# Later places for the token scatters and for the second load of expert weights

**Profile.** The page is one execution under the profiler, slowest core; times in us unless marked ns, Lnnn a source line. Parts: engine busy times, 40 slices in busy tenths (PEclk is TensorE's granted clock), DMA queues, the critical chain, the costliest instruction groups (busy, mean ns, idle before and its releaser), DMA issues.

```text
span 740.5 us, 14275 instructions
## 1 busy us (share of the span) xinstructions
PE 589.6 (80%) x4045; PEld 474.4 (64%) x4045; DVE 482.5 (65%) x1462; ACT 379.0 (51%) x1107; POOL 374.0 (51%) x526
## 2 busy tenths in 40 slices
PE   1588899999979938969997797876159999899930
PEld 1478787877757827757875575554048878688820
DVE  1646667867996725788665784367537776455587
ACT  1012556667746625764566844463226666566620
POOL 6767846483642627774235412530715555455550
PEclk9999999999989978997999977897569999999965
DMA  8989999999999953410024429646535555455688
GB/s 279 208 224 335 335 334 334 332 321 322 306 332 316 314 179 96 131 58 29 31 80 145 122 89 401 217 133 252 166 101 152 158 164 161 139 156 160 193 282 286
DMA packets 135740, 155.02 MB, mean 209 GB/s; under 512 B 15248, under 2 KB 124944, under 8 KB 135408
## 3 DMA queue, kind: packets, MB, share of 16 engines
q1 hardware_dynamic: 113312, 109.92, 51.2%
q10 hardware_dynamic: 14720, 23.20, 9.1%
q0 software_dynamic: 7632, 20.98, 7.7%
HBM read 53.92 MB, written 100.28 MB: 208 GB/s over the span
## 4 chain that ended last, share of the span: by engine, by line
PE 41%; SPq 31%; DMA 8%; DVE 8%; issue 6%; ACT 3%; ACTq 1%; POOL 1%; DVEq 0%; POOLq 0%
SPq L1359 28%; PE ps L605 11%; PE pS L578 6%; PE pc L557 3%; DMA stage<-in_pad 3%; DMA expert_rows<-stage 3%; DMA work<-y_rows 2%; PE pS L537 2%; SPq L1342 2%; PE ps L478 2%; PE ps L523 1%; PE po L597 1%; PE po L508 1%; DVE xs L1048 1%; PE ps L348 1%
## 5 line engine op out<-in xcount | busy, mean ns | idle before, releaser
L1332 POOL DMA_INDIRECT y_rows<-tk,work x95 | 94.0, 990 | 85.3 <-ACT tk L1240 77.1
L557 PE MATMUL pc<-arena,tk 128*128 128x128 f32 x768 | 109.2, 295 | 15.7 <-DVE arena L773 8.4
L557 PEld LDWEIGHTS pc<-arena,tk 128*128 128x128 f32 x768 | 97.4, 203 | 28.4 <-DVE arena L773 14.5
L1308 POOL TENSOR_TENSOR arena<-arena 128x512 f32<-128x512 f32 x64 | 90.5, 1431 | 18.8 <-ACT arena L1108 18.6
L605 PE MATMUL ps<-arena,work 128*128 x380 | 99.6, 385 | 0.4 <-ACT work L1235 0.4
L1322 POOL DMA_INDIRECT expert_rows<-stage,ixl x64 | 63.9, 998 | 38.5 <-issue 17.7
L985 DVE TENSOR_SCALAR work<-ps 128x256 f32<-128x256 f32 x95 | 40.2, 423 | 59.2 <-PE ps L605 57.4
L1173 ACT ACTIVATE work<-pS,work 128x128 f32<-128x128 f32 x256 | 72.5, 370 | 10.0 <-issue 7.4
L605 PEld LDWEIGHTS ps<-arena,work 128*128 128x128 f32 x380 | 65.8, 193 | 6.2 <-issue 1.0
L791 DVE TENSOR_REDUCE work<-pS 128x4 f32<-128x512 f32 x64 | 43.9, 686 | 33.0 <-PE pS L537 30.4
L578 PE MATMUL pS<-arena,tk 128*128 x190 | 59.7, 396 | 4.7 <-ACT tk L1230 3.7
(11 more groups left out here) (271 smaller groups left out, 1389.5 us busy)
## 6 DMA issues: line engine op xcount, KB each, us to landing
expert_rows<-stage SPq DMA_DIRECT2D x32, 2080.0 KB, 21.6
work<-expert_rows SPq DMA_DIRECT2D x95, 130.0 KB
arena<-in_w ACTq DMA_DIRECT2D x8, 1536.0 KB
stage<-xn_rows SPq DMA_DIRECT2D x64, 130.0 KB
xn_rows<-xnD ACTq DMA_DIRECT2D x16, 512.0 KB
work<-y_rows SPq DMA_DIRECT2D x16, 512.0 KB, 5.8
tk<-in_tk SPq DMA_DIRECT2D x1, 2048.0 KB, 9.3
out<-xs SPq DMA_DIRECT2D x16, 128.0 KB, 3.3
```

The lines of the kernel that those rows point to most:

```text
L557: i = pe.matmul(pv, tk[:, h, 128 * d:128 * d + 128], kvv[:, ci, :, :].rearrange("p b (i h j) -> p (b i) h j", i=8, h=8)[:, :, hl, :], star ...
L1308: pool.tensor_tensor(kv[kk % 4][:, c, half, :].rearrange("p (i h j) -> p i h j", h=8, i=8), i0, i1, ALU.mult).then_inc(s_kv, 1)
L1332: pool.indirect_dma_start(out=Yr, out_offset=bass.IndirectOffsetOnAxis(ap=xg[n % NX][:, 256:257].bitcast(U32), axis=0), in_=y[n % 4], in_o ...
```

**Old kernel.**

| what | value |
|---|---|
| median of 3 runs | 742.38 us |
| profiled execution, its own time | 742.38 us |
| profiled execution, span | 740.5 us |
| PE, DVE, ACT, POOL busy | 80%, 65%, 51%, 51% |
| granted TensorE clock, mean | 0.906 of full speed |
| POOL scatters to expert_rows (L1322) | 64, 998 ns each |
| bytes moved by DMA | 155.02 MB, mean 209 GB/s |

**Computes.**

```python
x = x + long_convolution_attention(layernorm(x), k, bias, ctx, ctx, heads=8)
x = x + low_rank_experts(layernorm(x))          # 16 experts, top 2
x = x + cross_attention(layernorm(x), ctx)      # 16 heads, int8-quantised inputs and weights
flat = layernorm(x).reshape(-1, 256)            # 2048 rows
scores = sqrt(softplus(flat @ router_w.T))
_, idx = top_k(scores + expert_bias, 4)
topv = take_along_axis(scores, idx, axis=1); topv /= topv.sum(-1) + 1e-20
for e in range(32):                             # gate_w, up_w, down_w of expert e
    g, u = clip(flat @ wg.T, -7, 7), clip(flat @ wu.T, -7, 7)
    out += probs[:, e] * ((silu(g) * u) @ wd.T)
x = x + out + shared_expert(flat)
```

**Patch.** The groups' first ticks of SP's stage loads and POOL's scatters become one first tick plus `GOFF[g]`, which is 0, 512, 1024, 1408 and 1536. So the third group moves from 2770 to 2950 on POOL and from 2700 to 2879 on SP; the fourth from 3136 to 3334 and from 2999 to 3263; the fifth from 3340 to 3462 and from 3200 to 3391. The fifth group's ticks now lie among the fourth's. The first two groups stay. The second weight load moves from ACT's tick 3030 to 3233.

```diff
-            "w1": 3030, "xnC": 878, "q": 923, "PT": 1035}
+            "w1": 3233, "xnC": 878, "q": 923, "PT": 1035}
...
-            "xc": 1070, "list": (1926, 2438, 2770, 3136, 3340)}
-        T_SP = {"fill": 1162, "st": (1855, 2367, 2700, 2999, 3200)}
+            "xc": 1070, "list": 1926}
+        T_SP = {"fill": 1162, "st": 1855}
...
                 for g in range(NG):
-                    for n in at(t, T_POOL["list"][g], 16, KT * (GROUPS[g][1] - GROUPS[g][0])):
+                    for n in at(t, T_POOL["list"] + GOFF[g], 16, KT * (GROUPS[g][1] - GROUPS[g][0])):
...
                 for g in range(NG):
-                    for n in at(t, T_SP["st"][g], 16, KT * (GROUPS[g][1] - GROUPS[g][0])):
+                    for n in at(t, T_SP["st"] + GOFF[g], 16, KT * (GROUPS[g][1] - GROUPS[g][0])):
```

**Effect.** New time over old: 1.0063, so slower.

| | before | after |
|---|---|---|
| median of 10 runs | 740.35 us (736.26 to 743.47) | 746.40 us (743.73 to 751.21) |
| ratio to before | 1 | 1.0063, 95% interval 1.0036 to 1.0090 |
| profiled execution, span | 740.5 us | 733.0 us |
| granted TensorE clock, mean | 0.906 | 0.919 |
| last rstd (final operation starts) to first gather | 31.3 us | 41.1 us |

The ratio is not the quotient of the two medians (1.0082): it covers all 29 recorded runs of the kernel after, whose mean is 745.1 us, against a mean of 740.5 us for before. 0.63% of 740.35 us is 4.7 us.

A forecast was written before the change was run, and what follows sets the result against it. The prediction took the last stretch before the expert loop as bound by chains, not throughput. It summed 742.4 + 1.5 (later scatters) + 1.5 (weight load) - 0.5 (issue off ACT) to about 745.0 us, range 741.8 to 749.0.

The forecast's parts named there:

- The path is the scatters' landing and the unit table: Before the expert loop, the first gather needs all 64 scatters landed and the unit table written; at most some 4 us separate them.
- the table's 1 us of cover: Before the first gather, the unit table hides about 1 us of the last scatters' delay, leaving a cost of 1 to 2 us.
- Seven scatters behind the last rstd start the final 16 about 2.4 us later: On POOL, seven third-group scatters now follow the last row-block's rstd, so the final 16 start about 2.4 us later.
- The weight load stretches the scatters by 1 to 2 us: The 4.7 MB load, moved beside scatters and reloads, fits the idle DMA share only without stalls; it costs 1 to 2 us.
- 0.5 us for the issue taken off ACT in the last block: Taking the weight load's issue off ACT inside the last block's attention gives back about 0.5 us.
- The strongest case against the forecast: ACT, POOL and DMA free for the last two blocks, table some 2 us sooner: 740.5 us; faster by over 0.3% given 0.12.
- about 3 us more: From last rstd to first gather: 1.5 us for the later scatters plus 1.5 us for the load stretching them.
- The base: Time of the kernel before, 742.4 us, to which the forecast added its terms.

**Why the direction and the size were right, and where the sum was wrong.**

**The outcome and its main cause.** 745.0 us was forecast, 2.6 us slower than 742.4; measured were 746.4 us against 740.35 in the same comparison, over all runs 0.63% slower (interval 0.36% to 0.90%), which is 4.7 us. The main cause is the second weight load, which now runs beside the last scatters. Moving the load alone made the kernel 0.71% slower (interval 0.37% to 1.06%); moving one of its three transfers made it 0.01% slower (interval -0.32% to 0.34%). Moving the scatters alone cost 0.08% with the last two groups in order (interval -0.21% to 0.36%) and 0.36% with them interleaved as in the change (interval 0.07% to 0.65%), where POOL waited 5.8 us for the last group's indices; in the kernel after that wait was 0.3 us. With load and scatters late and the groups in order the loss was 0.61%, so the interleave is not needed for it.

**"The path is the scatters' landing and the unit table" held, but the table's 1 us of cover was a property of one state of VectorE.** The table is the list of 128-row units that SP needs before it can gather; the forecast had it hide 1 us of the scatters' delay. In the profile of before SP's wait ended with the table, after the last scatter had been issued, and the first gather came 4.9 us after that scatter's start. In the kernel after it came 2.7 us after it, so 2.3 us were hidden, and the table was done at 521.9, 17 us before the last scatter landed. The some two dozen small operations between the last group's indices and the table took 10.4 us in the profile of before and 3.8 us after; the difference is idle time of 0.4 to 1.9 us ahead of single operations, as between these two of before:

```profile
534.64 0.19 DVE L929 TENSOR_TENSOR work<-tk,pk 128x32 f32<-128x32 f32 x1 [0.36 <-DVE tk L632]
536.76 0.19 DVE L932 TENSOR_TENSOR work<-work,tk 128x32 f32<-128x32 f32 x1 [1.93 <-remote]
```

**"Seven scatters behind the last rstd start the final 16 about 2.4 us later" was right.** (The rstd is the last step of a row-block's layernorm statistics, on POOL.) They started 9.7 us after the last block's rstd against 7.2, so 2.5 us later. At 1.27 us each, seven don't fit into the 7.2 us in which POOL had waited for indices.

**"The weight load stretches the scatters by 1 to 2 us" was right in its mechanism and mis-sized.** With the load alone moved, the last 16 scatters took 25.9 us instead of 19.1: 6.8 us, some four times the estimate of 1.5. In the change it was 9.7. The estimate asked whether the bytes fit into the idle share of the DMA engines, with about 12 us for the load at 400 GB/s; in the change one of its three transfers took 20.6 us to land. What counts is the round trip of the scatters. POOL scatters out of a ring of 7 stage buffers, each reloaded by SP when its scatter has landed; with a scatter each 1.27 us, landing plus reload has 8.9 us (7 x 1.27). With the load alone moved, one slow turn was a landing of 5.99 us and a reload of 8.84 us, together 14.8 (the reload's wait in the queue included). The Trainium skill ("DMA: Bandwidth & Descriptors", Issuing engines are not separate DMA queues) says that DMAs started by different engines run on the same 16 DMA engines and interleave. The trace agrees: the load is on ACT's queue, the reloads on SP's, the scatters on POOL's, and while the load was under way, at a share of 1.03, landings took up to 7.3 us and reloads up to 9.5.

**The gain was mostly looked for in the wrong place.** The forecast gave back 0.5 us for the issue taken off ACT in the last block. With the load alone moved, the rstd of block 14 to that of block 15 took 21.1 us instead of 22.8, and in the change 21.0: 1.7 us, not 0.5. Why is not shown. With only a third moved it was 21.1 as well; with load and scatters late and the groups in order it was 23.5, with one wait of VectorE of 2.82 us in it.

More was given back, 5 us, between the rstd of blocks 13 and 14 (24.6 us before, 19.5 after), and it came from the scatters. Two waits of VectorE of 2.54 us each, which stood near the end of eight scatters, are gone. TensorE's granted clock stayed at full speed, 2.4 GHz, on the mean of that stretch (1.00), where it had been 0.86, part of it at 1.2 GHz, with eight matmuls in 2.08 us in place of 1.13 right after TensorE had stood idle for 2.35 us. All four kernels with late scatters show 19.5 us, the four with early ones 24.4 to 24.6. The strongest case against the forecast had named free engines in the last two blocks as a way to a faster kernel; that happened, and the late load took more.

**So the nearness of 745.0 to 746.4 owes something to luck.** Two errors cancel. From the last rstd to the first gather the forecast had about 3 us more, and the profiles show 9.9 (31.25 before, 41.13 after): 2.5 for the later start and 9.7 for the slower scatters, less 2.3 that the table had hidden. In the two blocks before that the forecast had 0.5 us less, and they show 6.7. The base was off as well: 742.4 us in the first three runs, 740.35 in the ten of the comparison. From the rstd of block 13 to the first gather, gains and losses together, the change is 2.9 us longer than the mean of two profiles with the old order (81.7 against 78.8), and the late load alone 2.7. The timed runs lose 4.7 and 5.2. Both stretches lie at the low end of the intervals, and no stretch shows the rest: it stays open.

**Also open is what holds VectorE.** Its waits of 1 us and more mostly begin after 3 to 18 scatters in a row, and strike whatever work is then due: the attention and the unit table with the scatters in their old places, the last group's routing with the scatters alone moved. Where a pause of POOL, for stages or for indices, had broken the series shortly before or during the table, the table had none of them and took 3.8 us in the kernel after. The number of scatters alone does not settle it: the kernel after has series of 8 and of 13 scatters and in neither a wait of VectorE of 1 us that the profile leaves unexplained.

In the Trainium skill ("SBUF — State Buffer", SBUF: two separate sides) VectorE and GpSimd share one pair of ports under an exclusive lock, and the loser blocks. The traces do not show this as the cause. A lock between these two would by itself leave out ScalarE, which in the profile of before stood still beside VectorE and went on at the same instant (2.99 us, both from 473.59; then 1.99 us, from 476.59 and VectorE from 476.56). In the kernel after, three of these four operations end their waits with a result of TensorE, so a late signal from there is another candidate. Neither was tried by itself.

**What to carry to other kernels.**

Before a large transfer is moved into a stretch of small dependent ones, don't compare its bytes with the idle share; compare the round trip of the small ones with what their ring of buffers can cover. Here the load stood better where nobody waited for a landing, though it filled the DMA engines there to a share of 0.90 (0.06 in the same stretch with the load moved away) and that block took 1.7 us longer with it. And when work leaves one stretch for another, look at both: the same scatters cost 5 us of VectorE's and TensorE's time in the middle of a block, and moved alone they made the last block and the tail some 5 to 7 us longer.

**What the runs showed of the hardware that was not expected.**

- Beside a 4.7 MB load the landing of a 130 KB scatter, 2.45 us when the load was over, took 5.8 us and in one case 7.3, and a reload of a stage as much as 9.5 us, at a DMA share of 1.03.
- One third of that load cost 3.0 us of scatter time, all of it 6.8; the first was not to be seen in the timed runs (ratio 1.0001), the second was (1.0071).
- VectorE's small operations, 0.09 to 0.19 us each, in part ran with 0.4 to 2.2 us of idle time ahead of them late in a long series of indirect DMAs: 10.4 us for a chain that otherwise took 3.8. The cause is open.
- A block with two waits of 2.54 us on VectorE, and of 2.99 and 1.99 us on ScalarE beside them, was 5 us longer than without, with a mean granted clock of 0.86 instead of 1.00.
- Taking the issue and the bytes of the load out of the last block made it 1.7 us shorter (22.8 to 21.1 us).
